# Order and banks of the key and query features in a linear-attention stage

**Profiler page.** One profiled execution on the slowest core, in us unless ns is written; L12 is line 12 of the kernel. 1 busy time (PEld: TensorE's weight loads), 2 busy tenths in 40 slices (PEclk: granted clock), 3 DMA queues, 4 the chain that ended last, 5 costly groups with the idle time before them and its releaser, 6 DMA issues.

```text
span 885.8 us, 25494 instructions
## 1 busy us (share of the span) xinstructions
PE 858.6 (97%) x8624; PEld 663.0 (75%) x8624; DVE 650.1 (73%) x1908; ACT 572.1 (65%) x1105; POOL 365.7 (41%) x476
## 2 busy tenths in 40 slices
PE   5999999999998999999999999999998999999997
PEld 3565656566666888888888888888986777777775
DVE  6787888955566766766766767776649888888885
ACT  3666666655456665665555665666545898898885
POOL 5433453800001122322221222222117998898894
PEclk9999999999999999999999999999999999999999
DMA  8000000000005444444444444444410000000000
GB/s 239 19 1 2 1 2 1 13 0 0 0 0 119 98 114 110 123 116 115 120 121 110 102 108 112 105 104 108 119 35 18 25 24 12 24 24 12 24 24 24
DMA packets 50883, 53.73 MB, mean 61 GB/s; under 512 B 12112, under 2 KB 30032, under 8 KB 50832
## 3 DMA queue, kind: packets, MB, share of 16 engines
q1 hardware_dynamic: 49536, 53.04, 23.3%
q10 hardware_dynamic: 1296, 0.01, 0.1%
HBM read 9.52 MB, written 4.69 MB: 16 GB/s over the span
## 4 chain that ended last, share of the span: by engine, by line
PE 89%; DVE 4%; ACT 4%; issue 1%; DMA 1%; POOL 1%; POOLq 0%; DVEq 0%; SPq 0%; ACTq 0%
PE bank L1687 13%; PE bank L1704 7%; PE bank L1463 6%; PE bank L1666 6%; PE bank L1511 6%; PE bank L1416 5%; PE bank L1418 5%; PE bank L1417 5%; PE bank L1644 5%; PE bank L1575 3%; PE bank L1577 3%; PE bank L1576 3%; PE bank L1411 3%; PE bank L1654 2%; PE bank L1455 2%; PE bank L1424 2%
## 5 line engine op out<-in xcount | busy, mean ns | idle before, releaser
L1687 PEld LDWEIGHTS bank<-qf,kf 64*128 64x128 f32 x2048 | 128.0, 187 | 19.9 <-DVE kf L1277 7.8
L1687 PE MATMUL bank<-qf,kf 64*128 64x128 f32 x2048 | 139.5, 278 | 2.7 <-DVE kf L1277 0.4
L615 ACT ACTIVATE qf<-bank 128x512 f32<-128x512 f32 x128 | 69.2, 594 | 38.8 <-PE bank L1644 38.8
L808 POOL TENSOR_TENSOR ez<-two,z 128x32 f32<-128x32 f32 x16 | 93.5, 5842 | 1.3 <-DVE z L1201 0.6
L782 POOL TENSOR_TENSOR var_eps<-mean_var,eps_tile 128x4 f32<-128x4 f32 x48 | 14.9, 311 | 190.5 <-DVE mean_var L986 190.5
L1234 DVE TENSOR_TENSOR aw_odd<-bank,causal 128x512 f32<-128x512 f32 x128 | 79.6, 684 | 5.6 <-PE bank L1687 4.3
L827 POOL TENSOR_TENSOR anTl<-xnT,anTh 128x512 fp32r<-128x512 f32 x14 | 18.0, 1284 | 153.8 <-ACT anTh L663 153.8
L519 ACT CAST qk_stack<-qf 128x512 fp32r<-128x512 f32 x126 | 78.0, 619 | 2.5
L1184 DVE TENSOR_TENSOR qk_stack<-qf,qk_stack 128x512 fp32r<-128x512 f32 x94 | 63.9, 694 | 20.1 <-ACT qk_stack L519 18.8
L841 POOL TENSOR_TENSOR ctxnT<-ctxv,rden 128x512 f32<-128x512 f32 x15 | 19.3, 1285 | 127.1 <-DMA rden<-inverse_sums 127.1
L658 ACT ACTIVATE ctxT<-bank,delta_col 128x512 f32<-128x512 f32 x32 | 22.0, 689 | 75.6 <-PE bank L1711 75.6
(11 more groups left out here) (255 smaller groups left out, 2351.1 us busy)
## 6 DMA issues: line engine op xcount, KB each, us to landing
qk_stack<-qk_high SPq DMA_DIRECT2D x128, 128.0 KB, 2.7
qk_stack<-qk_low SPq DMA_DIRECT2D x128, 128.0 KB, 2.7
ctxv<-ctxT SPq DMA_DIRECT2D x32, 128.0 KB
out_x<-x_all SPq DMA_DIRECT2D x16, 256.0 KB, 2.3
rden<-inverse_sums SPq DMA_DIRECT2D x30, 128.0 KB
x_all<-in_L_attn_x SPq DMA_DIRECT2D x7, 512.0 KB, 7.0
x_all<-in_L_attn_x SPq DMA_DIRECT2D x2, 256.0 KB, 4.8
w_clean<-in_L_ffn_W SPq DMA_DIRECT2D x2, 256.0 KB, 5.0
```

The lines of the kernel that those rows point to most:

```text
L615: nc.scalar.activation(to[:, :], src[y][:, :], ACT.Relu).then_inc(feat_ready, 1)
L808: nc.gpsimd.tensor_tensor(ez[:, :, :], two[:, :, :], z[:, :, :], ALU.pow).then_inc(ez_ready, 1)
L1687: last = mm(DIAG_BANK[b][e][:, at:at + P], k[rows, cols], q[rows, cols], start=True, stop=True)
```

**Starting point.**

| what | before |
|---|---|
| time, median of 3 runs (lowest to highest) | 887.27 us (886.94 to 888.0) |
| the profiled execution: its time, its span | 887.49 us, 885.8 us |
| TensorE busy | 858.6 us, 97% |
| VectorE busy | 650.1 us, 73% |
| ScalarE busy | 572.1 us, 65% |
| weight loads of the scores (L1687): idle before them, of it until VectorE's key relu | 19.9 us, 7.8 us |
| one relu of ScalarE to a query block (L615), of VectorE to a key block (L1277) | 594 ns, 689 ns |

**Computes.**

```python
def step(carry, inp):
    kv_state, k_state = carry
    q_ch, k_ch, v_ch = inp
    qp = jax.nn.relu(jnp.einsum('bhtd,hdm->bhtm', q_ch, proj))
    kp = jax.nn.relu(jnp.einsum('bhtd,hdm->bhtm', k_ch, proj))
    ctx_hist = jnp.einsum('bhtm,bhmd->bhtd', qp, kv_state)
    ...
    aw = jnp.einsum('bhtm,bhsm->bhts', qp, kp) * mask
    ctx_intra = jnp.einsum('bhts,bhsd->bhtd', aw, v_ch)
    ...
```

**Patch.** The banks of the features are dealt out anew: queries take banks 4 and 5, keys take banks 0 and 1. TensorE computes the two key blocks ahead of the two query blocks. ScalarE relus the second key block first and the two query blocks after it. The counts waited for follow the new order: the keys' relus wait for two of the four feature matmuls, the queries' relus for all four. The waits of the scores are unchanged in number, and now stand for the relus of both key blocks.

```diff
-        Q_BANK, KEY_BANK = [bk[0], bk[4]], [bk[1], bk[5]]
+        Q_BANK, KEY_BANK = [bk[4], bk[5]], [bk[0], bk[1]]
...
             def features(i, g, first):
 
-                for a, y in ((0, 0), (0, 1), (1, 1)):
+                for a, y in ((1, 1), (0, 0), (0, 1)):
                     src = (Q_BANK, KEY_BANK)[a]
-                    act.wait_ge(feat_psum, 4 * (GROUPS * i + g) + 2 * (a + 1))
+                    act.wait_ge(feat_psum, 4 * (GROUPS * i + g) + 2 * (2 - a))
...
             def key_features(i, g, first):
 
-                dve.wait_ge(feat_psum, 4 * (GROUPS * i + g + 1))
+                dve.wait_ge(feat_psum, 4 * (GROUPS * i + g) + 2)
...
             def features(i, g):
                 pe.wait_ge(stacked[g], 16 * COPIES * (i + 1))
-                for a, dst in enumerate((Q_BANK, KEY_BANK)):
+                for a, dst in ((1, KEY_BANK), (0, Q_BANK)):
```

**Forecast.** TensorE was taken to set the attention stage's pace, stopping for key relus. Removing 23 stalls of 0.12 us gives 2.8 us, 2.5 us after remainders, so 884.8 us, range 882.9 to 886.7.

**Effect.** New time over old: 0.9963, so close to no change.

| what | before | after |
|---|---|---|
| time, median (lowest to highest) | 887.41 us (886.93 to 888.62), 8 runs | 884.56 us (882.6 to 885.88), 8 runs |
| the profiled execution: its time, its span | 887.49 us, 885.8 us | 884.85 us, 883.1 us |
| idle of the scores' weight loads until VectorE's key relu, 350 to 600 us | 6.8 us, 26 times | 3.5 us, 11 times |

The ratio is 0.9963, with a 95% interval of 0.9952 to 0.9975: the change makes the kernel faster by about 0.37%.

A forecast was written before the change was run, and what follows sets the result against it.

The forecast's parts named there:

- This step of the prediction: Second sequence's scores: keys computed first are ready some 0.3 us earlier, removing their wait for VectorE's key relu at groups 3 and 1.
- The stall in group 0: Scores' wait for VectorE's key relu in group 0, which follows qk_low without idle; claimed to stay whatever the features' order.
- The sum: Attention stage: 15 stalls at group 3 and about 8 at group 1 removed, 2.8 us, less remainders: 2.5 us.
- 23 stalls of 0.12 us: Score-load stalls removed at groups 3 and 1, each costing about 0.12 us, not its 0.22 to 0.3 us of idle.
- the price: Cost of one stall of the scores' loads in an attention step: about 0.12 us.
- the yardstick: Attention steps compared from features to next work: 2.63 us without the stall, 2.75 us with it.
- The rival: ScalarE's second-key-block relu becomes the gate, some 0.1 us late in most of 63 steps: 890 us; chance of slower 0.06.
- The price of 890 us: The rival's time: ScalarE's late second-key-block relu costs 3 us net of the gain.

**Why the prediction was right, and what it missed.**

**The main cause.** The kernel is faster because VectorE's relu of the first key block starts after two feature matmuls instead of four, so that the scores of the second sequence, which overwrite its bank, wait less for it. Two kernels that differ in that one count show it. The change, with ScalarE's old order kept in the stage's very first group alone, took 882.73 us, a ratio of 0.9943 (0.993 to 0.9957) to the kernel before. The same kernel with VectorE's relu waiting for all four matmuls again took 888.12 us, a ratio of 1.0002 (0.9993 to 1.0012). This step of the prediction was right. The relu's start came 0.23 us earlier in the step (0.91 to 0.68 in group 3); the prediction had some 0.3.

**The stall in group 0.** The prediction had it stay, since VectorE runs qk_low just ahead of the relu there. It stayed: 81.27 us before, 81.21 after, over 16 steps. With qk_low moved behind the relu it went, and the kernel took 878.3 us.

**The sum was too small.** It was 23 stalls of 0.12 us, 2.8 us. In the one profiled execution the steps really gave 5.2 us (368.60 to 363.40, summed from each group's feature loads to the next): 2.31 in group 3, 1.56 in group 1 and 1.27 in group 2, for which the prediction had nothing. In the twelve middle tiles the price was about right: a group 3 step gave 0.13 us (6.60 to 6.47). Missing from the sum were the first two and the last two tiles, where nine steps of groups 1 to 3 gave 0.22 to 0.25 us each, 2.1 us together, and the twelve middle steps of group 2, 0.05 us each, 0.6 us together. What failed is the yardstick: it took a step without recorded idle time (2.63 us) for one without a wait. The rows list no idle time under 0.15 us, and a weight load takes 188 ns in the records while the next starts some 60 ns later (16 loads in 1.09 us), so a short wait does not show. In that very step the second sequence's loads began only 0.06 us after VectorE's relu had ended (451.36 after 451.30).

**A loss at the start of the stage was missed.** The prediction weighed ScalarE's new order in the steady steps only. In the very first group the second key block's relu has one more wait, for the transposes of the stage before. Placed first, it holds the query relus back; TensorE then idled 1.75 us instead of 0.81 and, in the profiled execution, ran at half clock for some 3 us. That interval grew from 4.37 to 6.87 us. With the old order there alone it took 4.53 us, with the clock at 1.00 throughout. So it is luck that the predicted 884.8 us met the measured 884.56 so closely: two misses cancel, 2.4 us more from the steps than the sum's 2.8 and, in the profiled execution, 2.5 us lost at the start. Without that loss the kernel took 882.73 us, just below the predicted range of 882.9 to 886.7.

**The rival.** It feared ScalarE's relu of the second key block as the new gate, ending some 0.1 us too late in most steps, at 890 us. No listed wait of the score loads in the attention stage is put down to it, but it did become the last gate in groups 1 and 3 of the twelve middle tiles, where it ends about 1.40 us into the step, behind a copy of ctxT that stands ahead of it in ScalarE's stream. In a group 1 step after the change VectorE's relu ended at 451.15 us and ScalarE's at 451.28, and the second sequence's loads began at 451.40. In the kernel with qk_low moved behind the key relu, VectorE's relu ended 1.36 us into a group 0 step and 1.36 into the group 3 step ahead of it, but ScalarE's at 1.25 and 1.39: the 32 score loads took 2.04 us in the one and 2.15 in the other. As an estimate from these rows, 24 such steps at 0.11 us hold 2.6 us back. The price of 890 us failed because this is a gain not made and no new loss: in groups 1 and 3 ScalarE's first relu was as late before (it started 0.81 us into the step at 449.82, and 0.80 into the one at 449.89 after), hidden behind VectorE's. Moving the copy behind the relu was not tried.

**What the new banks add.** Keys first and VectorE's early count with the banks and ScalarE's order of before took 883.35 us, ratio 0.9949 (0.9936 to 0.9963). The new banks and order are worth 0.86 us by the traces, which the times do not resolve. ScalarE is late in groups 1 and 3 with either order, so which block it relus first matters mainly in group 2 (0.55 of the 0.86 us).

**What to carry to other kernels.**

When a bank is handed on through another engine, compute first what the slowest hand-over needs, and let that engine's wait count no more than it uses; then look at what stands ahead of the hand-over in its stream, which here was worth as much again (4.4 us for one instruction moved). Measure such a step from a fixed point to the same point of the next step, not by listed idle time alone, which left out waits of about 0.1 us here; and when one gate is moved, look which one ends next. When an instruction moves to the head of a stream, read every conditional wait it carries, in the first and last passes above all.

**What the runs showed of the hardware.**

An idle time of 1.75 us of TensorE, after 0.66 us of work and 0.55 us of idle loads ahead of it, was followed by a granted clock of 0.50 from 278 to 280 us; idle times of 0.81 and 0.98 us in the same place left it at 1.00. The Trainium skill (TensorE: Matmul & The Clock Gate, What's actually happening) names two states of the gate, a full and a half rate. The 0.50 between stretches of 1.00 agrees, and the 0.84 and 0.81 beside it are 2 us stretches in which it changed: 277.4 to 280.7 us alone reads 0.50, 276 to 277.3 and 280.8 to 282 us read 1.00.

An idle time alone does not settle it. In the last feed-forward TensorE idles 3.05 to 3.07 us in every kernel here (ahead of 668.57 us before); the clock fell to 0.50 at its end or soon behind it in five of the six profiled executions, and stayed at 1.00 behind the same 3.06 us in the sixth, that of the change with the first group's order mended. Whether the fall at the start of the stage comes in every execution is open too: only one of the change was profiled, and of its eight timed runs the four with a mean clock of 0.997 took 882.6 to 884.4 us, the four with 0.995 or 0.996 took 884.71 to 885.88.
